# Two-layer graph kernel: single-precision weight products in layer 0 and a new order of the adjacency preparation

## The diff under test

- Layer 0's weight products take fp32 operands, one matmul in place of three fp16 ones. The split of the layer-0 weights (Wh and Wl of layer 0) and hTl of layer 0 go away, ACT writes hT in fp32, and G and HW are copied without the factor wback0.
- The blocks are loaded in the order 0 to 7, with block 0 between the halves of x and block 1 ahead of the weights. Before, it was block 1, both halves of x, the weights, block 0, block 2 and so on.
- Batches: slot 8 is now the weights, slots 0 to 7 the blocks. `BATCHES` goes from `((2,), (0, 1), (3,), (4, 5), (6, 7), (8,))`, where slot 0 was the weights, to `((0,), (1,), (2, 3), (4, 5), (6, 7, 8))`.
- DVE computes `norm_factors` behind the scale of the second batch. POOL normalises four tiles of x that ACT did before.
- In the last block DVE makes the diagonal tile of ATl first, so that POOL can start on it. POOL's addition of layer-1 weights and of x + bias waits for zw0.
- All four `second_products` stand ahead of product 0 (two were inside it); fewer `keep_clock_up` matmuls. The product of the layer-1 weights with themselves goes to bank psY0 behind the first half of product (0, 4).

```diff
-BATCHES = ((2,), (0, 1), (3,), (4, 5), (6, 7), (8,))
+BATCHES = ((0,), (1,), (2, 3), (4, 5), (6, 7, 8))
...
-            load_block(LOAD_ORDER[0])
             sp.dma_start(x_in[:, 0:Q, :], x[:, 0:Q, :]).then_inc(x_landed[0], 16)
+            load_block(0)
             sp.dma_start(x_in[:, Q:M, :], x[:, Q:M, :]).then_inc(x_landed[1], 16)
+            load_block(1)
             sp.dma_start(wcat[0][:, :, :], w0).then_inc(w0_landed, 16)
-            for r in LOAD_ORDER[1:]:
+            for r in range(2, M):
                 load_block(r)
...
+            pool.wait_ge(ln_shift, 1)
+            for t in tiles(0):
+                nc.gpsimd.tensor_scalar(xn[:, t, :], x_in[:, t, :], rstd[:, t:t + 1], shift[:, t:t + 1],
+                                        ALU.mult, ALU.add).then_inc(xn_pool, 1)
...
+            pool.wait_ge(z_scale, 1)
             pool.wait_ge(w1_landed, 16)
             nc.gpsimd.tensor_tensor(wcat[1][:, 0:3, :], wcat[1][:, 0:3, :], wcat[1][:, 4:7, :], ALU.add).then_inc(w1_ready, 1)
...
-            def weight_products(out_ps, h_tile, w, layer):
-
-                h, l = hTh[:, node_tile(h_tile)], hTl[:, node_tile(h_tile)]
-                nc.tensor.matmul(out_ps, h, Wh[layer][:, w], start=True, stop=False)
-                nc.tensor.matmul(out_ps, h, Wl[layer][:, w], start=False, stop=False)
-                return nc.tensor.matmul(out_ps, l, Wh[layer][:, w], start=False, stop=True)
+            def state_weights(out_ps, t, blocks):
+
+                pe.wait_ge(hT_hi, t // Q + 1)
+                return nc.tensor.matmul(out_ps, hT[:, node_tile(t)], wcat[0][:, blocks, :].rearrange("p k o -> p (k o)"),
+                                        start=True, stop=True)
...
+            batch_total(4)
+            split_degrees(4)
+            for t in range(M):
                 first_products(t)
+            split_degrees(5)
             second_products(0)
-            split_degrees(4)
+            split_degrees(6)
             second_products(1)
-            split_degrees(5)
-            keep_clock_up(psT[0], 2)
-            split_degrees(6)
-            keep_clock_up(psT[0], 2)
             split_degrees(7)
-            keep_clock_up(psT[0], 2)
+            second_products(2)
             pe.wait_ge(f_col, 1)
             nc.tensor.matmul(f_ps, ones_bf[:, :], squares_bf[:, 1:2, 1], start=True, stop=True).then_inc(f_sum, 1)
-            keep_clock_up(psT[0], 3)
+            second_products(3)
...
-            pe.wait_ge(w1_ready, 1)
-            gram_of([wcat[1][:, i, :] for i in range(NB[1])], psT[0][:, 0:P]).then_inc(gram, 1)
             product(0, 2, range(M))
             product(0, 3, range(M))
-            pe.wait_ge(hw_copied, 1)
-            second_products(2)
-            pe.wait_ge(hw_copied, 2)
-            second_products(3)
-            product(0, 4, range(M))
+            product(0, 4, range(Q))
+            pe.wait_ge(r_made, r_count(0, 0))
+            pe.wait_ge(w1_ready, 1)
+            gram_of([wcat[1][:, i, :] for i in range(NB[1])], psY[0][:, 0:P]).then_inc(gram, 1)
+            product(0, 4, range(Q, M))
...
             def adjacency_lo(r):
-                dve.wait_ge(at_hi, place(r) + 1)
-                nc.vector.scalar_tensor_tensor(ATl[:, r, :, :], A32[:, r, :, :], scale[:, slot(r):slot(r) + 1],
-                                               ATh[:, r, :, :], ALU.mult, ALU.subtract).then_inc(at_lo, 1)
+                dve.wait_ge(at_hi, r + 1)
+                ks = slice(0, M)
+                if r == M - 1:
+                    nc.vector.scalar_tensor_tensor(ATl[:, r, r, :], A32[:, r, r, :], scale[:, slot(r):slot(r) + 1],
+                                                   ATh[:, r, r, :], ALU.mult, ALU.subtract).then_inc(at_lo_last, 1)
+                    ks = slice(0, M - 1)
+                nc.vector.scalar_tensor_tensor(ATl[:, r, ks, :], A32[:, r, ks, :], scale[:, slot(r):slot(r) + 1],
+                                               ATh[:, r, ks, :], ALU.mult, ALU.subtract).then_inc(at_lo, 1)
...
-            weights_lo(0, scale[:, 0:1])
...
-            transposed_lo(0, psW[2])
...
-            transposed_lo(1, psW[3])
```

More of the change, by code:

```diff
@@ L83, in build @@
         NB = [3, 4]
-        Wh = [sb(f"Wh{i}", [P, NB[i] * F], F16) for i in range(2)]
-        Wl = [sb(f"Wl{i}", [P, NB[i] * F], F16) for i in range(2)]
+        Wh = sb("Wh", [P, NB[1] * F], F16)
+        Wl = sb("Wl", [P, NB[1] * F], F16)
         bias_b = sb("bias_b", [P, F])
@@ L114, in build @@
         bmax, bdiag, bound = sb("bmax", [5, 1]), sb("bdiag", [5, 5], BF16), sb("bound", [P, 5])
-        wscale1, wback0, wback1, k0, c1k, dk = (
-            sb(n, [P, 1]) for n in "wscale1 wback0 wback1 k0 c1k dk".split())
+        wscale1, wback1, k0, c1k, dk = (
+            sb(n, [P, 1]) for n in "wscale1 wback1 k0 c1k dk".split())
         c0, c0inv, c1, c1inv, c2, c2inv, c3, c3inv, c4, c4inv, grow, growp, growi, q2, q2p, q2i = (
@@ L133, in build @@
         (w0_landed, w1_landed, bias_landed, out_landed, consts, ident_made, dve_step, w0_ready, w1_ready,
-         gram, gram_max, total, scaled, at_hi, at_lo, zd_hi, zd_lo,
+         gram, gram_max, total, scaled, at_hi, at_lo, at_lo_last, zd_hi, zd_lo,
          ln_var, ln_sd, ln_shift, xn_act, xn_pool, xn_dve, xT_done, hT_hi, hT_lo,
-         w_hi, w_lo, w1_scaled, g_done, hw_done, hw_copied, g_copied, degrees, back_made, root_in_ready, root_ready, f_col, f_sum, z_scale,
+         w_hi, w_lo, w1_scaled, g_done, hw_done, hw_copied, g_copied, degrees, root_in_ready, root_ready, f_col, f_sum, z_scale,
          b_squares, b_roots, b_cols, b_row_ps, b_row, b_bc_ps, b_bound_read,
@@ L139, in build @@
          result_made) = (sem(n) for n in """w0_landed w1_landed bias_landed out_landed consts ident_made dve_step w0_ready
-         w1_ready gram gram_max total scaled at_hi at_lo zd_hi zd_lo
+         w1_ready gram gram_max total scaled at_hi at_lo at_lo_last zd_hi zd_lo
          ln_var ln_sd ln_shift xn_act xn_pool xn_dve xT_done hT_hi hT_lo
-         w_hi w_lo w1_scaled g_done hw_done hw_copied g_copied degrees back_made root_in_ready root_ready f_col f_sum z_scale
+         w_hi w_lo w1_scaled g_done hw_done hw_copied g_copied degrees root_in_ready root_ready f_col f_sum z_scale
          b_squares b_roots b_cols b_row_ps b_row b_bc_ps b_bound_read
@@ L228, in zero_hi @@
             def zero_hi(r):
-                pool.wait_ge(at_hi, place(r) + 1)
+                pool.wait_ge(at_hi, r + 1)
                 zero_diagonal(AZh[:, r, :], ATh[:, r, r, :], zd_hi)
             def zero_lo(r):
-                pool.wait_ge(at_lo, place(r) + 1)
+                if r == M - 1:
+                    pool.wait_ge(at_lo_last, 1)
+                else:
+                    pool.wait_ge(at_lo, r + 1)
                 zero_diagonal(AZl[:, r, :], ATl[:, r, r, :], zd_lo)
+            zero_hi(0)
+            zero_lo(0)
             pool.wait_ge(w0_landed, 16)
@@ L239, in _ @@
             nc.gpsimd.tensor_scalar(wcat[0][:, 0, :], wcat[0][:, 0, :], 2.0, 1.0, ALU.mult, ALU.mult).then_inc(w0_ready, 1)
-            for r in LOAD_ORDER:
+            pool.wait_ge(ln_shift, 1)
+            for t in tiles(0):
+                nc.gpsimd.tensor_scalar(xn[:, t, :], x_in[:, t, :], rstd[:, t:t + 1], shift[:, t:t + 1],
+                                        ALU.mult, ALU.add).then_inc(xn_pool, 1)
+            for r in range(1, M):
                 zero_hi(r)
                 zero_lo(r)
+            pool.wait_ge(z_scale, 1)
             pool.wait_ge(w1_landed, 16)
@@ L287, in adjacency_hi, with transposed @@
                                      scale=scale[:, slot(r):slot(r) + 1]).then_inc(at_hi, 1)
+            def transposed(call, ps):
+                act.wait_ge(xT_done, call + 1)
+                nc.scalar.activation(hT[:, half(call)], ps[:, :], ACT.Relu, scale=1 / H_SCALE).then_inc(hT_hi, 1)
             def transposed_hi(call, ps):
@@ L291, in transposed_hi, with weights_hi @@
                 nc.scalar.activation(hTh[:, half(call % 2)], ps[:, :], ACT.Relu).then_inc(hT_hi, 1)
-            def weights_hi(layer, s):
-                nc.scalar.activation(Wh[layer][:, :], wcat[layer][:, 0:NB[layer], :].rearrange("p k o -> p (k o)"),
-                                     ACT.Copy, scale=s).then_inc(w_hi, 1)
+            def weights_hi():
+                act.wait_ge(w1_scaled, 1)
+                act.wait_ge(w1_ready, 1)
+                nc.scalar.activation(Wh[:, :], wcat[1][:, 0:NB[1], :].rearrange("p k o -> p (k o)"), ACT.Copy,
+                                     scale=wscale1[:, :]).then_inc(w_hi, 1)
             def split_hi(p, k, src, s):
@@ L315, in _ @@
             nc.scalar.activation(ident_bf[:, :], ident[:, :], ACT.Copy).then_inc(ident_made, 1)
+            adjacency_hi(0)
+            deviation(0, slice(0, M))
             adjacency_hi(1)
[L317 to L322, removed]
+            normalise(0, x_in, tiles(1)[:2])
             adjacency_hi(2)
-            transposed_hi(0, psW[2])
```

(137 more changed lines are left out.)

70 lines of the change are left out of this document (30 added, 40 removed).

## What the kernel has to compute

```python
# x (8,1024,128), adj (1024,1024) mostly zero, Ws (3,128,128), weight_1 (128,128,7)
h = relu(layernorm(x))
# layer 0, Chebyshev: L = -(D^-1/2 (A without diagonal) D^-1/2), D the row sums
Tx0 = h;  Tx1 = L @ Tx0;  Tx2 = 2 * L @ Tx1 - Tx0
x = x + Tx0 @ Ws[0] + Tx1 @ Ws[1] + Tx2 @ Ws[2] + bias
h = relu(layernorm(x))
# layer 1: powers of adj with the diagonal, both adjacencies are the same
x = x + sum over the 7 parts [h, A h, A^2 h, A^3 h, A h, A^2 h, A^3 h] @ weight_1[..., k]
```

## Baseline

| what | value |
|---|---|
| time, median of 3 runs | 110.0 us (109.21 to 110.51) |
| the profiled execution | 110.42 us, span 108.4 us |
| PE, PEld busy | 83%, 70% of the span |
| DVE, ACT, POOL busy | 56%, 39%, 16% |
| DMA busy | until about 21 us, then only the stores at the end |
| ATh on ACT, one block | 1143 ns, x8 |
| ATl on DVE, one block | 1323 ns, x8 |
| degrees complete, root_in on DVE | 32.01 us |
| row scale zw0 | 35.32 us |
| first matmul of product 0 | 36.19 us |
| from 70 us to the end | PE busy 34.93 of the last 39 us |

### Its profile

One profiled execution on the slowest core, in us unless ns is written; L12 is line 12 of the kernel. 1 busy time (PEld: TensorE's weight loads), 2 busy tenths in 40 slices (PEclk: granted clock), 3 DMA queues, 4 the chain that ended last, 5 costly groups with the idle time before them and its releaser, 6 DMA issues.

```text
span 108.4 us, 3084 instructions; the slowest of 8 cores (105.9 to 108.4 us)
## 1 busy us (share of the span) xinstructions
PE 89.6 (83%) x1276; PEld 76.0 (70%) x1279; DVE 60.6 (56%) x223; ACT 41.8 (39%) x86; POOL 17.5 (16%) x39
## 2 busy tenths in 40 slices
PE   0397783939973599999899997899879999999991
PEld 0041553929840499999599892787469999999990
DVE  2028677887959922057989877240238764433221
ACT  6004669468630840230740227365725443210000
POOL 2003021131298040040000201511310000000000
PEclk9999999995799557999999999999999999999999
DMA  1989999700000000000000000000000000001111
GB/s 29 209 255 314 320 326 339 223 0 0 6 0 0 0 0 6 0 3 6 0 0 6 3 0 0 6 0 0 0 6 0 0 6 0 0 6 48 53 50 48
DMA packets 3037, 6.15 MB, mean 57 GB/s; under 512 B 336, under 2 KB 1616, under 8 KB 3024
## 3 DMA queue, kind: packets, MB, share of 16 engines
q1 hardware_dynamic: 3024, 5.97, 18.7%
HBM read 5.44 MB, written 0.52 MB: 55 GB/s over the span
## 4 chain that ended last, share of the span: by engine, by line
PE 50%; DVE 24%; ACT 8%; DMA 8%; issue 4%; POOL 2%; SPq 2%; DVEq 0%; ACTq 0%
DMA A<-in_adj_dram 8%; PE psW L487 7%; PE psW L484 7%; PE psW L485 7%; DVE ATl L706 6%; PE psY L487 3%; PE psT L487 3%; PE psY L484 3%; PE psT L485 3%; PE psT L484 3%; PE psY L485 3%; ACT HV L309 2%; DVE Zl L716 2%; PE psT L386 2%; ACT ATh L286 2%
## 5 line engine op out<-in xcount | busy, mean ns | idle before, releaser
L487 PE MATMUL psW<-Zl,ATh 128*128 128x128 f16 x168 | 29.4, 219 | 1.5 <-DVE Zl L716 1.5
L484 PE MATMUL psW<-Zh,ATh 128*128 128x128 f16 x168 | 29.5, 219 | 0.6 <-ACT Zh L298 0.6
L485 PE MATMUL psW<-Zh,ATl 128*128 128x128 f16 x168 | 29.5, 219 | 0.0
L487 PEld LDWEIGHTS psW<-Zl,ATh 128*128 128x128 f16 x168 | 16.4, 98 | 2.2 <-DVE Zl L716 2.2
L484 PEld LDWEIGHTS psW<-Zh,ATh 128*128 128x128 f16 x168 | 16.4, 98 | 1.4 <-ACT Zh L298 0.9
L485 PEld LDWEIGHTS psW<-Zh,ATl 128*128 128x128 f16 x168 | 16.4, 98 | 0.3
L286 ACT ACTIVATE ATh<-A,scale 128x1024 f16<-128x1024 f32 x8 | 9.1, 1143 | 11.6 <-DVE scale L684 11.6
L484 PE MATMUL psT<-Zh,ATh 128*128 128x128 f16 x76 | 13.5, 219 | 0.0
L485 PE MATMUL psT<-Zh,ATl 128*128 128x128 f16 x76 | 13.5, 219 | 0.0
L487 PE MATMUL psT<-Zl,ATh 128*128 128x128 f16 x76 | 13.5, 219 | 0.0
L487 PE MATMUL psY<-Zl,ATh 128*128 128x128 f16 x60 | 12.6, 242 | 0.2 <-DVE Zl L716 0.2
(11 more groups left out here) (178 smaller groups left out, 187.2 us busy)
## 6 DMA issues: line engine op xcount, KB each, us to landing
A<-in_adj_dram SPq DMA_DIRECT2D x8, 512.0 KB, 11.3
x_in<-in_x_dram SPq DMA_DIRECT2D x2, 256.0 KB, 6.6
out_dram<-result SPq DMA_DIRECT2D x8, 64.0 KB, 1.6
w_in<-in_L_gnn_weight_dram SPq DMA_DIRECT2D x1, 448.0 KB, 15.0
w_in<-in_L_gnn_Ws_dram SPq DMA_DIRECT2D x1, 192.0 KB, 6.9
bias_b<-in_L_gnn_bias_dram SPq DMA_DIRECT2D x1, 64.0 KB, 14.7
```

What stands on the lines that cost most here:

```text
L484: nc.tensor.matmul(y_tile(p, t), h, z[:, k, :], start=first, stop=False)
L485: nc.tensor.matmul(y_tile(p, t), l, z[:, k, :], start=False, stop=False)
L487: last = nc.tensor.matmul(y_tile(p, t), h, zl[:, k, :], start=False, stop=(k == M - 1 and (p != 2 or t % 2 == 1)))
```

## Timing with the edit

New time over old: 1.0224, so slower.

| | before | changed |
|---|---|---|
| time, median | 109.99 us (109.21 to 110.51, 4 runs) | 111.82 us (111.42 to 112.36, 4 runs) |
| ratio | | 1.0224, interval 1.0178 to 1.0271 |
| span of the slowest core in the profile | 108.4 us (core 2) | 110.6 us (core 0) |
| root_in begins (degrees complete) | 32.01 us | 33.57 us |
| zw0 begins | 35.32 us | 35.19 us |

The last five lines of the table are from the slowest core of each profile. G and zw0 give the operand of product 0: ACT makes its eight high parts (Zh), DVE its eight low parts (Zl), and PE needs one of each for every column of the product. `dr` and `alpha` are two small DVE operations between zw0 and the first Zl; `bound` is one near the end of product 0.

The account below looks back on a forecast made before the run. Adjacency preparation, mostly on DVE, was taken to bound the kernel up to 36 us, PE behind that. The terms 1.8 + 1.0 + 0.5 + 0.7 + 1.3 - 0.8 gave 4.5 us, so 105.5 us, range 103.0 to 108.8.

Parts of the forecast that it names:

- the term on POOL: Before product 0: POOL's additions no longer slow two small DVE operations, about 1.5 us gained, 0.7 us counted.
- The path to the degrees: DVE's work ahead of the degrees gets 3.3 us shorter; dearer fp32 products on PE give back 0.8 us.
- splits that go away: On DVE's path: the layer-0 weight split and two hTl splits leave, 1.8 us gained.
- earlier blocks: Adjacency preparation on DVE: blocks 0 and 1 come earlier, their splits fill idle DVE time, 1.0 us gained.
- POOL's diagonal copy: End of adjacency preparation: POOL's copy of 1.29 us overlaps DVE's last split instead of following it, about 0.5 us gained.
- the dearer fp32 products: Layer-0 weight products on PE: perhaps 5 us at full clock; PE becomes the limit for a while, about 0.8 us lost.
- The strongest rival: From 16 us on: low clock queues fp32 work on PE, degrees 3 to 4 us late; 111.5 us, slower by over 1% 0.07.
- The term for product 0: Inside product 0 on PE: twelve weight matmuls of 0.11 us leave for gaps of PE, 1.3 us gained.

## Review

### Why the prediction was wrong

The forecast was 105.5 us with a range of 103.0 to 108.8 us; measured were 111.82 us, slower than before.

**The main cause.** The change makes POOL's additions (layer-1 weights, x + bias, then x + bias + HW) wait for the row scale zw0. They then run beside the DVE operations that follow it: the small operations dr and alpha took 0.81 and 1.11 us where they took 0.16 and 0.22, the eight low splits of G (Zl) 5.29 where they took 2.18. From zw0 to the last split it is 7.82 us instead of 3.17, and PE, which needs a split for each column of product 0, waits. With this one wait taken out of the changed kernel it took 106.05 us instead of 111.82. With the additions moved even later, behind the last split, it took 105.91 us. And the wait alone, put into the kernel before, made that slower by 1.2% (110.69 against 109.58 us).

**The step that failed** was the term on POOL. The prediction said that the additions would stop slowing two small DVE operations, worth 1.5 us, of which it counted 0.7, since they would now run beside the first splits: it priced the new collision at 0.8 us. The first half was right: the two went from 1.16 and 0.88 us to 0.17 us each. The second cost 4.65 us. The trace of the kernel before had the numbers to size it. There x + bias was two additions, from 32.32 to 34.80 us, and each held one two-operand DVE operation until it was done: rinv ended at 33.60 us, d at 34.82. Behind zw0 stand ten such operations, close together (dr, alpha and the eight splits), and five additions of six us in all came beside them. Each addition held one operation again: dr, alpha and the first three splits, which ended at 39.15, 40.42 and 41.7 us, each 0.15 us behind one of POOL's additions. The collision went from two held operations to five, and three of these were splits that PE waited for one by one. In the kernel before with the wait put in, where four additions came beside the ten, the splits took 4.27 us and not 5.29: one held operation less.

The trace also shows which operations suffer. While POOL added, the DVE operations with two inputs in SBUF were slow (dr, alpha, Zl), and the one-input `squares` reduction between them kept its 0.16 us. The Trainium skill, page "SBUF — State Buffer", section "Who interferes with whom", has this rule: a DVE instruction with two SBUF inputs contends with a GpSimd instruction that reads SBUF, as the second input comes through a shared read interface. The trace agrees in these operations.

**The path to the degrees** was wrong too, by as much. The prediction took 3.3 us off DVE's work ahead of the degrees (splits that go away 1.8, earlier blocks 1.0, POOL's diagonal copy 0.5) and gave 0.8 us back for the dearer fp32 products. DVE finished its last ATl only 1.0 us sooner (29.8 against 30.75 us; 1.3 us by the medians of the eight cores), and then PE was the limit: DVE waited 3.77 us, and the degrees were complete at 33.57 us against 32.01. The three terms have no run of their own. The one for the diagonal copy had little to gain: that copy (29.63 to 30.91 us) already ran beside DVE's last split, which ended at 30.75. The work of the fp32 products was sized about right (5 us at full clock forecast; on a core at the full rate, core 2, it was 1.9 us for G and 3.8 us for HW, 5.7 us in all). But all those for G and half of those for HW stand ahead of the last degree sum in PE's order, and the 0.8 us was worked out from no row. The stretch from 34 to 40 us, where the prediction put some of these products, had none in the kernel before. With the weight products in a single bf16 pass (lower halves left out), everything else as changed, the kernel took 109.61 us, so with the additions late the queue on PE cost about 2.2 us.

But the same products keep PE busy right up to product 0. Without POOL's wait the kernel with fp32 products (106.05 us) beat the one with the bf16 pass (107.83 us): the former ran product 0 at the full rate from its first column on all eight cores, in the latter PE had stood idle for 2.7 us and began at half the rate, and its earlier degrees only met POOL's additions.

**The strongest rival** named in the prediction, a low clock from 16 us on, degrees 3 to 4 us later than the splits allow and product 0 at half clock, at 111.5 us, came near the measured time, and much of it was seen: the granted clock was 0.50 from 16 to 28 us, and the degrees came 3.77 us behind the last split. But it isn't what made the kernel slow. The kernel without POOL's wait had the same queue (3.43 us behind the last split, degrees complete at 32.97 us on its slowest core) and took 106.05 us. Whether the idle matmuls that the change removes are what lowered the clock from 16 us on wasn't tested.

**The term for product 0** (1.3 us for twelve weight products moved out of it) held, and was too small a part of what was to be had there. The slowest cores' spans, taken apart:

| us | before | changed | difference | forecast | changed, no wait on POOL |
|---|---|---|---|---|---|
| start to the degrees (root_in) | 32.01 | 33.57 | +1.56 | -3.3 + 0.8 | 32.97 |
| root_in to zw0 | 3.31 | 1.62 | -1.69 | -1.5 | 1.62 |
| zw0 to the last Zl | 3.17 | 7.82 | +4.65 | +0.8 | 3.17 |
| last Zl to `bound` | 11.41 | 9.24 | -2.17 | -1.3 | 7.75 |
| `bound` to the end | 58.5 | 58.35 | -0.15 | 0 | 58.7 |
| span | 108.4 | 110.6 | +2.2 | -4.5 | 104.2 |

Without POOL's wait the rest of the change is worth 4.2 us of span, close to the 4.5 us forecast, and that is partly luck: the degrees came 1.0 us later instead of 2.5 us sooner, and product 0 made up for it. Of the 3.66 us between the last Zl and `bound`, 1.3 us are the products moved, and the remaining 2.3 us go with the clock, which the slowest core of the kernel before had at half until almost 42 us. Another core of the same profile shows both sizes: core 7 ran product 0 at the full rate (39 matmuls from 38 to 40 us, against 22 on the slowest core) and took 9.06 us for the stretch, 2.35 us less than the slowest core and 1.3 us more than the 7.75 us of the kernel without those products in it.

POOL's wait cost the changed kernel 4.65 us in the third line and about 1.5 us in the fourth, since PE idled through it and its clock fell. That the clock is what fills the fourth line is read from traces. Fourteen idle matmuls ahead of product 0 held it on five cores, and there that stretch took 7.47 us; on three it fell and the stretch took 9.10 us; the time (111.7 us) was set by those three and didn't move. What would hold the clock on every core while the splits are slow wasn't settled.

### What to carry to other kernels

Before you move work of POOL off one stretch of DVE, look at what DVE does in the stretch it moves to: see whether operations with two SBUF inputs stand in a row there, and whether another engine waits on each. If they do, price the collision by POOL's work, not by DVE's: here each addition held one DVE operation until it ended. The six us of additions belonged either into the time in which DVE waits for PE, or behind the last split: both gave 106 us. And price a dear operation on PE by what stands behind it in PE's order and by what PE does next: here the fp32 products delayed the degrees, and yet the kernel with them was 1.8 us faster than the one with cheap ones, with PE busy up to product 0 and at the full rate in it.

### What the runs showed of the hardware that was not expected

- While POOL added (1.25 us for 128 x 512), DVE got through one split per addition: PE could take the first three Zl at 39.20, 40.48 and 41.75 us, 1.27 us apart; POOL was done at 41.55 us, and the other five were ready by 43.01 us, about 0.27 us each. These additions were hardly slowed (2.49 us for two of them beside DVE, 2.49 us for the same two while DVE waited).
- POOL can be held as well: a diagonal copy of 0.29 us took 1.28 us in the kernel before when it started at 29.63 us, beside a two-input ATl split on DVE.
- On eight cores at once, product 0 ran at 0.055 us a matmul of 128 columns wherever the clock held. Half the rate, 0.107 us, was seen in it only behind a wait of PE (1.50 us on the slowest core of the kernel before, 2.88 us in the changed kernel, 2.74 us with bf16 products and early additions). The length of the last wait alone doesn't decide it: in the kernel before, cores 1 and 7 both waited 0.85 us for the first Zh, and core 1 began at half the rate, core 7 at the full rate.
- The granted clock in the records isn't always what the matmuls show. In the kernel with bf16 products and early additions, core 7 is recorded at 1.00 for the whole of 36 to 40 us while its matmuls start 0.107 us apart, and cores 2, 3, 4 and 6 have such windows too. The matmul count of a window is the safer reading:

```profile
36.00:38.00 2.00, 2.00 (x20) 1.96 (x20) 1.65 (x7) 2.00 (x7) 0.00 (x0) 1.00 0.00 0
38.00:40.00 2.00, 2.00 (x22) 2.00 (x20) 0.00 (x0) 1.17 (x3) 1.71 (x2) 1.00 0.00 0
```
